# A two-layer transformer with mixture-of-experts: chunks of 16, 24 and 24 tiles, one scatter to one return, zeros stored late from ScalarE's queue, last pieces scaled by ScalarE

### Which function is being tuned?

```python
x = x + attn_a(layernorm(x))          # softmax(q k^T / sqrt(8) + bias) v, Wo, bo
x = x + ffn(layernorm(x))
x = x + attn_b(layernorm(x))          # Wqkv, Wout
x = x + ffn(layernorm(x))

def ffn(x):                           # 8192 rows of 128
    probs = softmax(x @ gate_w.T)     # 8 experts
    topk_probs, topk_idx = top_k(probs, 2)
    hidden = relu(x @ w1[e] + b1[e])  # 128 -> 512
    out = hidden @ w2[e] + b2[e]      # 512 -> 128
    return sum over the two chosen e of topk_probs * out
```

### What does the change do?

The chunks become 16, 24 and 24 tiles (39, 55 and 55 tiles of slots, 149 in all). After the second chunk's scatters GpSimd makes 24 returns and then alternates one scatter with one return (before: 39 returns, then two scatters to one return). The first fetches move from steps 74 and 76 to 88 and 90, the additions of the first two pieces from step 80 on to step 96 on. The zeros are stored from a buffer of their own, on ScalarE's queue, behind attention step 13. In the last three pieces (5, 6, 7) ScalarE scales the second share of a row, and one addition of VectorE takes the whole piece. The second normalisation is done between the routing parts ahead of the tile steps, and the second chunk's experts are found at step 16. The routing's integer table of places is built in space of the logits instead of a buffer of its own.

```diff
-CHUNK_TILES = (16, 32, 16)
+CHUNK_TILES = (16, 24, 24)
...
-                    if s == -1:
-                        router.clear_sorted(sp, zeros)
...
+                    if s == BATCH - 3:
+                        router.clear_sorted(act)
...
-                            if what == "heads0" and at == slot and final(st, 0):
-                                dve.wait_ge(router.zeros_stored, 16 * ZERO_STORES)
...
-        FETCH_STEPS = {74: 0, 76: 1}
-        COMBINE_STEP = 80
+        FETCH_STEPS = {88: 0, 90: 1}
+        COMBINE_STEP = 96
+        BACK_FIRST = 24
+        LAST_PIECES = CHUNK_START[2] // PIECE
...
                 scatter(1, 0, 2 * CHUNK_TILES[1])
-                for n in range(SLOT_START[1]):
+                for n in range(BACK_FIRST):
                     give_back(n)
-                done = SLOT_START[1]
-                for n in range(0, 2 * CHUNK_TILES[2], 2):
-                    scatter(2, n, n + 2)
+                done = BACK_FIRST
+                for n in range(2 * CHUNK_TILES[2]):
+                    scatter(2, n, n + 1)
                     give_back(done)
                     done += 1
...
             def _(act):
                 router.exponentials(act, 1)
+                router.norm.on_scalar(act, 1)
...
-                    if s == NORM_STEP:
-                        router.norm.on_scalar(act, 1)
...
                 tile_steps(step)
+                for j in range(LAST_PIECES, PIECES):
+                    act.wait_ge(pieces_loaded[j % 4], 16 * 2 * (j // 4 + 1))
+                    for t in range(PIECE):
+                        share, n = returned_rows[:, j % 4, t, EMBD:2 * EMBD], j * PIECE + t
+                        last = nc.scalar.activation(share, share, ACT.Copy, scale=gates[:, 1, n:n + 1])
+                    last.then_inc(second_scaled, 1)
...
-                    for i in range(2):
+                    scaled = j >= LAST_PIECES
+                    for i in range(1 if scaled else 2):
...
+                    if scaled:
+                        dve.wait_ge(second_scaled, j - LAST_PIECES + 1)
+                        x_rows = x_sb[:, j * PIECE:(j + 1) * PIECE, :]
+                        last = nc.vector.tensor_tensor(x_rows, x_rows, returned_rows[:, j % 4, :, EMBD:2 * EMBD], ALU.add)
...
-                    if s == NORM_STEP:
-                        router.norm.on_vector(dve, 1)
-                        router.mark_rows(dve, NORM_EARLY * TILES, ALL_TILES)
+                    if s == SECOND_STEP:
+                        find_experts(1)
...
+                router.norm.begin(dve, 1)
                 for part in range(4):
                     router.route(dve, 1, part)
+                router.norm.finish(dve, 1)
+                router.mark_rows(dve, NORM_EARLY * TILES, ALL_TILES)
...
-                find_experts(1)
```

More of the change, by code:

```diff
@@ L194, in on_scalar, with begin, finish @@
         self.nc.scalar.activation(self.root[:, span], self.var[:, span], ACT.Sqrt).then_inc(self.root_ready, 1)
+    def begin(self, dve, part):
+        span = slice(*self.parts[part])
+        self.nc.vector.tensor_scalar(self.var[:, span], self.mv_all[:, span, 1], LN_EPS, None,
+                                     ALU.add).then_inc(self.var_ready, 1)
     def on_vector(self, dve, part=0):
+        self.begin(dve, part)
+        self.finish(dve, part)
+    def finish(self, dve, part):
         span = slice(*self.parts[part])
         nc, var, root, rstd = self.nc, self.var[:, span], self.root[:, span], self.rstd[:, span]
-        nc.vector.tensor_scalar(var, self.mv_all[:, span, 1], LN_EPS, None, ALU.add).then_inc(self.var_ready, 1)
         dve.wait_ge(self.root_ready, part + 1)
@@ L315, in attention_phase @@
         heads_outT = sb("heads_outT", [P, SEQ])
-        zeros = heads_out[:].rearrange("p t e -> p (t e)")[:, 0:ZERO_ROWS * ROW_WORDS]
         stats = sb("stats", [P, TILES, 6])
@@ L324, in attention_phase @@
             (0, CHUNK_START[1] // TILES, a_ps[:, 1, 0:first_tiles]),
-            (CHUNK_START[1] // TILES, EARLY, a_ps[:, 2, 0:CHUNK_TILES[1] * EXPERTS])],
+            (CHUNK_START[1] // TILES, EARLY, a_ps[:, 2, 0:(EARLY * TILES - CHUNK_START[1]) * EXPERTS])],
             [(a_ps[:, 1, first_tiles:2 * first_tiles], a_ps[:, 1, 2 * first_tiles:3 * first_tiles])])
@@ L842, in after @@
                         router.begin_scatter(pool, 10 if biased else 20)
-                nc.gpsimd.memset(zeros, 0.0).then_inc(router.zeros_set, 1)
-                pool.wait_ge(router.zeros_set, 1)
                 if load:
@@ L970, in after @@
                         tables.on_vector(dve, b_ps[:, 1, :])
+                    if load and s == 0:
+                        tables.keep_places(dve)
                     if s != -2:
@@ L1173, in __init__ @@
         self.tile_starts = sb("tile_starts", [P, EXPERTS, max(CHUNK_TILES)])
-        self.places_int = ctx.enter_context(nc.sbuf_tensor("tb_places_int", [P, SLOT_START[-1] + 2 * ALL_TILES], I32))
+        self.zeros = sb("zeros", [P, ZERO_ROWS * ROW_WORDS])
+        self.places_int = None
         self.places = sb("places", [P, SLOT_START[-1] + 2 * ALL_TILES])
@@ L1200, in on_gpsimd @@
         pool.wait_ge(self.marked, 3)
+        nc.gpsimd.memset(self.zeros[:], 0.0).then_inc(self.marked, 1)
+        pool.wait_ge(self.marked, 4)
         nc.gpsimd.iota(self.places_int[:, 0:SLOT_START[-1]], [[P, SLOT_START[-1]]], base=0,
                        channel_multiplier=1).then_inc(self.marked, 1)
-        pool.wait_ge(self.marked, 4)
+        pool.wait_ge(self.marked, 5)
         nc.gpsimd.iota(self.places_int[:, SLOT_START[-1]:], [[P, ALL_TILES], [ALL_TILES * P, 2]],
@@ L1218, in on_vector @@
         dve.wait_ge(self.marked_v, 1)
-        dve.wait_ge(self.marked, 5)
-        nc.vector.tensor_copy(self.places[:], self.places_int[:]).then_inc(self.marked_v, 1)
-        dve.wait_ge(self.marked_v, 2)
         dve.wait_ge(self.gate_full, 1)
@@ L1224, in on_vector, with keep_places @@
         dve.wait_ge(self.gate_kept, 1)
+    def keep_places(self, dve):
+        dve.wait_ge(self.marked, 6)
+        self.nc.vector.tensor_copy(self.places[:], self.places_int).then_inc(self.marked_v, 1)
+        dve.wait_ge(self.marked_v, 2)
 class RouteSpace:
@@ L1266, in __init__ @@
         self.returned_rows = spaces.rows[:, 0:ALL_TILES * EMBD].rearrange("p (n t e) -> p n t e", t=PIECE, e=2 * EMBD)
-        self.zeros_set = sem("zeros_set")
         self.zeros_stored = sem("zeros_stored")
@@ L1313, in temp, with clear_sorted @@
         return self.temps[:, i * size:(i + 1) * size].rearrange("p (t e) -> p t e", e=EXPERTS)
-    def clear_sorted(self, sp, zeros):
-        sp.wait_ge(self.zeros_set, 1)
-        zeros = zeros.rearrange("p (o e) -> p o e", o=1)
+    def clear_sorted(self, eng):
+        eng.wait_ge(self.tables.marked, 4)
+        zeros = self.tables.zeros[:].rearrange("p (o e) -> p o e", o=1)
         for dram in self.xs_dram:
@@ L1323, in clear_sorted @@
             runs = rows[:, 0:whole].rearrange("p (n e) -> p n e", e=size)
-            sp.dma_start(runs, zeros.broadcast_to(list(runs.shape))).then_inc(self.zeros_stored, 16)
+            eng.dma_start(runs, zeros.broadcast_to(list(runs.shape))).then_inc(self.zeros_stored, 16)
             if whole < rows.shape[1]:
-                sp.dma_start(rows[:, whole:], zeros[:, 0, 0:rows.shape[1] - whole]).then_inc(self.zeros_stored, 16)
+                eng.dma_start(rows[:, whole:], zeros[:, 0, 0:rows.shape[1] - whole]).then_inc(self.zeros_stored, 16)
     def mark_rows(self, dve, lo, hi):
@@ L1550, in ffn_phase @@
         ys_ready = sem("ys_ready")
+        second_scaled = sem("second_scaled")
         combined = sem("combined")
@@ L1555, in ffn_phase @@
                     (gate_ps[:, 0, 128:128 + CHUNK_TILES[2] * EXPERTS],
-                     gate_ps[:, 0, 256:256 + CHUNK_TILES[2] * EXPERTS])]
+                     gate_ps[:, 0, 128 + CHUNK_TILES[2] * EXPERTS:128 + 2 * CHUNK_TILES[2] * EXPERTS])]
         last_logits = (BATCH - EARLY) * TILES * EXPERTS
@@ L1559, in ffn_phase @@
         router.x_normT = last_T
-        NORM_STEP, KEEP_STEP = 1, 17
+        KEEP_STEP, SECOND_STEP = 17, 16
         NORMALISE_STEPS = {0: 12, 1: 13, 4: 14, 7: 15}
@@ L1892, in hybrid @@
         tables.ident = ident
+        tables.places_int = route_space.logits[:].rearrange("p t e -> p (t e)").bitcast(I32)[
+            :, 0:SLOT_START[-1] + 2 * ALL_TILES]
         norm_space = [ctx.enter_context(nc.sbuf_tensor(n, [P, ALL_TILES], F32)) for n in ("rt_var", "rt_root")]
```

### What does the profiler show before the change?

How to read it: one execution, slowest core, us unless ns; L and a number is a source line. 1 busy time by engine, 2 the same in 40 slices (tenths; PEclk the granted TensorE clock), 3 DMA queues, 4 the chain that set the end, 5 groups by cost and what they waited for, 6 DMA issues and landing times. The chain is left out here.

```text
span 2761.2 us, 50215 instructions
## 1 busy us (share of the span) xinstructions
PE 2254.3 (82%) x14901; PEld 1098.9 (40%) x14901; DVE 1976.7 (72%) x3613; ACT 1722.5 (62%) x3924; POOL 1446.0 (52%) x1578
## 2 busy tenths in 40 slices
PE   2689899989989848859915799999999989589595
PEld 0122222222222328858911122222222224489495
DVE  7668777877878755637676688888888885666367
ACT  2377777777777615535602687887878875266363
POOL 3467777777776567777722121221221203677774
PEclk9699999999999969989955899999999999699898
DMA  5844335434444032232336644354354432333326
GB/s 147 225 121 110 93 85 130 102 85 118 109 95 99 19 112 75 79 95 80 86 82 193 158 113 121 90 132 110 86 138 98 105 84 68 86 79 81 97 76 188
DMA packets 326653, 293.54 MB, mean 106 GB/s; under 512 B 43872, under 2 KB 309432, under 8 KB 326488
## 3 DMA queue, kind: packets, MB, share of 16 engines
q1 hardware_dynamic: 302712, 250.91, 36.9%
q0 software_dynamic: 17728, 36.47, 3.9%
q10 hardware_dynamic: 6064, 4.33, 0.5%
HBM read 153.50 MB, written 136.18 MB: 105 GB/s over the span
## 5 line engine op out<-in xcount | busy, mean ns | idle before, releaser
L929 DVE TENSOR_REDUCE aa_row_max<-aa_a_ps 128x2 f32<-128x1024 f32 x512 | 601.7, 1220 | 192.6 <-PE aa_a_ps L592 186.9
L929 DVE TENSOR_REDUCE ab_row_max<-ab_a_ps 128x2 f32<-128x1024 f32 x512 | 601.8, 1219 | 167.9 <-PE ab_a_ps L592 162.4
L719 ACT ACTIVATE wide_space<-aa_b_ps 128x512 f32<-128x512 f32 x1024 | 575.3, 599 | 229.1 <-PE aa_b_ps L610 223.5
L719 ACT ACTIVATE wide_space<-ab_b_ps 128x512 f32<-128x512 f32 x1024 | 575.3, 599 | 177.3 <-PE ab_b_ps L610 171.1
L1733 ACT ACTIVATE f_hiddenT<-f_up_ps,wide_space 128x128 f32<-128x128 f32 x1192 | 341.0, 369 | 258.1 <-PE f_down_ps L1701 246.3
L818 POOL TENSOR_TENSOR wide_space<-wide_space,aa_band 128x576 f32<-128x576 f32 x256 | 360.3, 1407 | 205.7 <-ACT wide_space L719 205.7
L610 PE MATMUL aa_b_ps<-aa_q_stack,aa_k_stack 99*128 99x512 bf16 x1024 | 370.0, 396 | 67.8 <-ACT wide_space L719 31.1
L610 PE MATMUL ab_b_ps<-ab_q_stack,ab_k_stack 99*128 99x512 bf16 x1024 | 367.1, 392 | 61.6 <-ACT wide_space L719 30.6
L1651 POOL DMA_INDIRECT results_dram<-f_ys,f_return_to x298 | 347.6, 1167 | 108.5 <-DVE f_ys L1780 58.9
L1691 PE MATMUL f_up_ps<-f_xsT,wide_space 128*128 128x128 f32 x2384 | 330.7, 283 | 39.0 <-DVE wide_space L1769 36.5
L1468 POOL DMA_INDIRECT sorted_dram<-rows_space,rt_slot_of x256 | 267.1, 1043 | 123.8 <-issue 76.6
(11 more groups left out here) (267 smaller groups left out, 2698.3 us busy)
## 6 DMA issues: line engine op xcount, KB each, us to landing
f_xs<-sorted_dram SPq DMA_DIRECT2D x298, 65.0 KB, 1.9
aa_q_parts_dram<-rows_space SPq DMA_DIRECT2D x48, 384.0 KB, 7.1
aa_k_stack<-aa_k_parts_dram SPq DMA_DIRECT2D x96, 192.0 KB
aa_q_stack<-aa_q_parts_dram SPq DMA_DIRECT2D x96, 192.0 KB
ab_q_parts_dram<-rows_space SPq DMA_DIRECT2D x48, 384.0 KB, 7.1
ab_k_stack<-ab_k_parts_dram SPq DMA_DIRECT2D x96, 192.0 KB
ab_q_stack<-ab_q_parts_dram SPq DMA_DIRECT2D x96, 192.0 KB
rows_space<-results_dram SPq DMA_DIRECT2D x32, 512.0 KB, 6.4
```

The lines of the kernel that those rows point to most:

```text
L719: nc.scalar.activation(probs[:, slot % (2 * GROUP), c, :], b_ps[:, c % 2, :], ACT.Exp).then_inc(exp_done, 1)
L929: nc.vector.reduce_max(by_head[:, GROUP * g + 2 * i:GROUP * g + 2 * i + 2, c], a_ps[:, 2 * i:2 * i + 2, :], AX.X).then_inc(max_taken, 1)
```

### What were the times without the change?

| | |
|---|---|
| median of 3 runs | 2762.23 us (2759.63 to 2764.44) |
| the profiled execution | 2763.09 us, span 2761.2 us |
| TensorE matmul / VectorE / ScalarE / GpSimd busy | 2254.3 / 1976.7 / 1722.5 / 1446.0 us |
| returns L1651, x298 | 347.6 us busy, mean 1167 ns |
| scatters L1468, x256 | 267.1 us busy, mean 1043 ns |
| copies of an expert's weights L1769, x298 | 234.2 us busy, mean 787 ns |
| mean granted TensorE clock | 0.921 |

### What was predicted before the run?

The prediction took GpSimd to bound each expert stage where the change acts. It summed 2762 + 38 (expert stages) - 4 (ScalarE's share) + 5 (zeros) to about 2801, took 2799 us, range 2775 to 2816.

### Did it help?

The edit cost 2.7% of the run time.

The changed kernel takes 2834.49 us (median of 4, 2832.33 to 2845.91) against 2761.47 us for the kernel before: a ratio of 1.0272, 95% interval 1.0243 to 1.0301. It is slower, by about 73 us. The forecast was slower too, but 2799 us, and its range of 2775 to 2816 us does not hold the measured time. The profiled execution has a span of 2833.4 us against 2761.2 us.

A forecast was written before the change was run, and what follows sets the result against it.

The forecast's parts named there:

- The zeros: Attention: off SyncE's queue they free 12.0 and about 10 us, on ScalarE they cost about 14 a layer; net about +5.
- the rounding of its sum: Whole kernel: the terms summed to about 2801 us, and 2799 us was taken as the forecast.
- GpSimd's order sets the stall: Expert stages: tile 94 waits for the last scatter, behind late slots and 95 operations at 1.34 us each.
- The size of that term: Expert stages: tile 94 17 us later, additions behind the stall about 4 more; about +38 us over both layers.
- The 3 us expected from shorter routing: Second layer's expert stage: 3 us less routing on VectorE ahead of its first tile.
- ScalarE's share of the last pieces: Last three pieces: ScalarE's share saves some 4 us over both layers.
- The way to the other side: Expert stages: third chunk's slots ready when 24 returns end, scatters 28 us earlier a layer, about 2743 us; faster given 0.11.

The follow-up runs named there:

- both parts undone: Changed kernel with zero stores back on SyncE's queue, 39 returns ahead and two scatters to one return: 2732.11 us, ratio 0.9901 to the kernel before.

### Why the forecast had the side right and the size wrong

The change costs 73 us (2761.47 to 2834.49 us). The main cause is that the last scatter of the third chunk comes later, for which TensorE's tile 94 waits: GpSimd stands 27.9 us for the slots and then has 95 operations from the first of these scatters to the last, where it had 47 and no such wait. TensorE stands for 50.5 and 50.7 us there, where it stood for 28.3 and 29.4 us before, and the expert stages lose 43 us. The second cause is that the stores of the zeros, now issued from ScalarE's queue in the middle of attention, keep ScalarE from its exponentials for 29.5 and 29.8 us; less the 28 us that their move gains at the heads of the attentions, that is 29 us. The forecast was 2799 us, 35 us short; 24 of these lie in the zeros and 9 in the expert stages, and 2 in the rounding of its sum.

**GpSimd's order sets the stall: right.** The forecast read that the loads would stand at tile 94 until the last scatter, that GpSimd would run out of work for 28 us, as the slots of the third chunk come no earlier than before, and that 95 operations would then take 127 us. The trace has GpSimd idle for 27.9 us and 128.0 us from its first to its last scatter of that chunk. The pace was close and not quite rightly read: the 64.6 us before the change hold 47 operations (32 scatters and 15 returns) and not 48, so 1.37 us each, and the changed kernel did its 95 at 1.36. Two runs show it as the cause. With the slots computed 17 tile steps earlier, and nothing else altered, the stalls fell to 22.0 and 28.9 us and the kernel took 2795.12 us, 51 us less by the ratios to the kernel before and 50 us less in the expert stages of the traces. With 39 returns ahead and two scatters to one return the stalls were 20.7 and 18.5 us and the time 2779.88 us, 63 us less by the ratios and 58 us in the expert stages. The two should overlap, as both take away most of GpSimd's empty wait, the first by ending it and the second by filling it with returns that otherwise stand between the scatters; no run had both.

**The size of that term: low by 8 us of 46.** The forecast took +38 us for both layers, 17 of it in each up to tile 94, and 4 a layer behind it. Measured from the first tile, tile 94 came 14.5 us later in the first layer (254.4 against 239.9 us) and 12 us later in the second. This was less than forecast because the 8.3 us from the end of the last scatter to TensorE's next tile were carried over: before the change SyncE's queue issued a fetch of returned rows in between, ahead of the load, and now the load of tile 94 stands first and those 8.3 us are 3.4. From tile 94 to the end of the tiles it took 9.9 and 9.6 us more, against the 4 of the forecast. The additions of the first two pieces now all lie behind tile 94, where before some two thirds of them came ahead of it (they went from 1245.8 to 1280.6 us, tile 94 started at 1270.5), two loads behind it came late by another 1.6 and 1.1 us in the first layer and one by 1.9 in the second, and no run here parts the rest. The 3 us expected from shorter routing ahead of the second layer's first tile did not come: that tile starts 24.3 us after the last addition of the attention, 23.9 before.

**ScalarE's share of the last pieces: right.** -4 us were expected; the combinations of the first layer take 37.9 us in place of 40.8, and from the first of them in the second layer to the end it is 30.2 in place of 30.7. In the second layer almost nothing is won; that the fetches and the last store hold the end there is likely, but not shown.

**The zeros: this is the step that failed.** The forecast put the gain at 22 us (waits for a stack load that go) and the cost at 14 us a layer, one store's hold on the queue, net +5. The gain was more, about 28 us (17.0 and 10.9 between the traces of the two kernels, 14.7 and 13.5 against the run with the zeros back on SyncE's queue). The cost was twice as much, 27.9 and 29.2 us. It was read from one store that held SyncE's queue for 14 us. Two things were passed over. One is what else stood held in the same queue: the stack load behind the last big store took 8.56 us to issue before the change, a sign that an issue behind the big stores is held whatever it is, and that there is more than one hold. The other is what the new chunk sizes do to the stores. Each chunk is zeroed in runs of three slot tiles, with a small store for the remainder; 71 slot tiles leave one, 39 none, 55 again one, and there are now two chunks of 55. So there are two small stores, each right behind a big one, and each took about 12 us to issue (12.46 and 11.90 in the first layer). The 14 us were those of the one small store of before; had no small store followed the last big one, ScalarE would probably have been held once a layer and not twice, but the move with the old chunk sizes was not run. With the small stores issued ahead of the big ones, same bytes and same queue, the gap of ScalarE fell from 29.5 to 18.5 us and the kernel took 2816.04 us, 28 us less by the ratios and 20.5 by the spans. With the zeros back on SyncE's queue it took 2803.41 us, 45 us less by the ratios, 32 by the spans, and 27 by the stages of attention alone.

While a store was held on ScalarE's queue for 12.3 us in the second layer, SyncE's queue issued a stack load in 1.48 us and three small stores in 4.33 us, so the hold belongs to the queue of the engine that issues the stores. It was not free for the other queue: such a load took 0.39 us to issue where no zeros were under way. The Trainium skill, DMA: Bandwidth & Descriptors, in its section "Issuing engines are not separate DMA queues", says that DMAs from any engine end up on the same 16 DMA engines and that the issuing sequencer's time "is usually small relative to the DMA itself". No run here tests the first. The second does not hold for these stores: a held one took 11.9 to 12.5 us to issue, half of the 23.6 us that is the median of the ten stores from issue to landing; the measurement decides.

**The way to the other side** had been put at 28 us a layer, if the slots were ready when the 24 returns end. Made so, it brought 51 us in all by the ratios, of the 56 expected. The kernel still took 26 us more than the one before on the same chip (2795.12 against 2769.24): about the 24 us by which the zeros missed the forecast.

With both parts undone, the time was 2732.11 us, ratio 0.9901 (0.9872 to 0.9930): the loss lies in these two, and the rest of the change together is a gain that they hid.

### What carries over to other kernels?

Where one engine issues several kinds of work in program order, count its operations up to the one that others wait for, and look for the moment at which their inputs are known; work that is ready goes into the gap, and none between the operations that are waited for. A DMA issue that is held by large transfers ahead of it in its queue holds the engine that issues it: before moving a large transfer to another queue, add up all held issues it leaves behind in the old one (14 and 8.6 us here), also those of others' transfers, and recount the stores when a size changes, as remainders come and go with it.

### What was not expected of the hardware?

Issuing a small store (65 KB) behind one of 3.5 MB took ScalarE 11.9 to 12.5 us, in both layers. With the small ones ahead they went at once, and a 3.5 MB store was held 12.5 us instead; in the changed kernel a big store right behind a held small one took only 1.1 and 2.1 us in the two layers. And gaps of 29.5 and 29.8 us on ScalarE cost the attentions 28 to 29 us each: by the end of the stage nothing of it was made up. TensorE stood 29.46 us of the first and, in that stretch of 65 us, had a granted clock of 0.76 in place of 1.00.
